# Gate and up projections of an MLP by Strassen's seven block products, with the first weight chunk decoded earlier and parked in DRAM

### What does this kernel compute?

```python
# x: [2048, 512]; 16 heads of 32; MLP width 4096, weights as packed 4-bit codes and a scale per 32
sa, ca, ga, sb, cb, gb = (silu(c) @ wmod) in six parts;  ga, gb: |.| at least 0.25
h = layernorm(x) * (1 + ca) + sa
q, k, v = heads(h @ Wqkv + bqkv)
# linear attention with decay, over blocks of tokens, state S carried from block to block
x = x + ga * (lightning_attn(q, k, v, slopes) @ Wout + bout)
h = layernorm(x) * (1 + cb) + sb
Wg, Wu, Wd = dequant(gate), dequant(up), dequant(down)
gate, up = h @ Wg.T, h @ Wu.T
inter = (tanh(0.79788 * (gate + 0.044715 * gate**3)) * gate * 0.5 + gate * 0.5) * up
out = x + gb * (inter @ Wd.T)
```

### What was edited?

Tokens are halved within a tile of 512, gate's and up's output features by nibble and the 512 inputs into two halves, and the 2x2 block product of weights (A) and tokens (B) is made of seven products instead of eight. A product is 12 matmuls of 256 columns; a quad (two old steps: one tile, 256 features) has seven, 84 matmuls, and 24 of 512 columns for `down`. The sums of token blocks are made on GpSimd in the attention part (`token_sums`), those of weight blocks by `weight_sums` on GpSimd. Each unit of weights is now a whole packed row set (both nibbles), so a chunk has 6 units; the lo parts of weights go from VectorE to GpSimd (`unit_lo`). Partial results are shared: ScalarE copies bank to bank, VectorE adds into banks. Two units of chunk 0 are decoded in each of the attention groups 1 to 3, with their sums, split and written to DRAM (`park`), and all of them are read back into `wa` after the last group's V tiles. In the attention slots the state matmuls are 16 small ones per slot rather than four, and ScalarE's four copies into S are gone. The attention groups and the tiles of a chunk on most engines are unrolled. z's lo part stays on VectorE, behind both halves of z.

```diff
-STEPS = NT * FT
-UNITS = 12
+QUADS = 2 * NT
+UNITS = 6
+GU = 4
+BLK = 7
+A11, A22, A12, S1, S2, S3, S4 = range(BLK)
+B11, B21, B22, T1, T2, T3, T4 = range(BLK)
...
@@ TensorE @@
-            def gate_up(c, par, t, ft, first_steps):
...
+            def product(bank, par, t, a, wblk, hblk, start=False):
+                for m in range(2):
+                    out_ = B[bank][:, m * HT:(m + 1) * HT]
+                    for th in range(2):
+                        at = [gu_at(a, th, m, s_) + wblk * P for s_ in range(2)]
+                        w = [ffw[par][:, o:o + P] for o in at]
+                        h = [h2[:, bass.ds(t * H_TILE + ((s_ * BLK + hblk) * 2 + th) * HT, HT)] for s_ in range(2)]
+                        for k, (ws, hs) in enumerate(((0, 0), (0, 1), (1, 0))):
+                            ins = T_.matmul(out_, w[ws], h[hs], start=start and m == 0 and th == 0 and k == 0,
+                                            stop=False, skip_group_check=True)
+                return ins
+            def gate_up(s, par, t, a, start=False):
+                if not start:
+                    pe.wait_ge(z_done, s * 2 - 1)
+                product(0, par, t, a, A11, B11, start=True).then_inc(m1_mm, 1)
+                if not start:
+                    pe.wait_ge(z_done, s * 2)
+                product(3, par, t, a, S1, T1, start=True).then_inc(m5_mm, 1)
...
+                pe.wait_ge(q_copied, s + 1)
+                product(1, par, t, a, S2, T2).then_inc(m6_mm, 1)
+                product(0, par, t, a, A12, B21)
+                pe.wait_ge(v_copied, s + 1)
+                product(2, par, t, a, S3, T3).then_inc(m7_mm, 1)
+                product(1, par, t, a, S4, B22).then_inc(m3_mm, 1)
+                pe.wait_ge(V_saved, s + 1)
+                product(2, par, t, a, A22, T4).then_inc(m4_mm, 1)
...
+            def chunk(c, par):
+                pe.wait_ge(wlo_done, c * (2 * UNITS) + 2 * GU)
+                s0 = c * QUADS
+                gate_up(s0, par, 0, 0)
+                down(s0 - 1, 1 - par, 1, c * NT - 1)
+                gate_up(s0 + 1, par, 0, 1)
...
@@ ScalarE, one quad @@
+                    act.wait_ge(m1_mm, s + 1)
+                    nc.scalar.copy(B[1], B[0]).then_inc(q_copied, 1)
+                    act.wait_ge(m5_mm, s + 1)
+                    nc.scalar.copy(W_sb, B[3]).then_inc(W_saved, 1)
...
+                    act.wait_ge(m6_mm, s + 1)
+                    nc.scalar.copy(B[2], B[1]).then_inc(v_copied, 1)
+                    act.wait_ge(m7_mm, s + 1)
+                    nc.scalar.copy(V_sb, B[2]).then_inc(V_saved, 1)
... (square and tanh of both halves, unit_hi of the next chunk's unit, z's hi of both halves)
@@ VectorE, one quad @@
+                    if j % 2 == 1 and not (first and j == 1):
+                        accumulate(c * NT + ((j - 3) // 2), (j - 3) // 2 % NT)
+                    if i >= 0 and not last:
...
+                        k += decode(i, wf, base, k)
+                    dve.wait_ge(V_saved, s + 1)
+                    V.tensor_tensor(B[3], B[3], V_sb, ALU.add).then_inc(V_added, 1)
+                    dve.wait_ge(m3_mm, s + 1)
+                    V.tensor_tensor(B[1], B[1], W_sb, ALU.add).then_inc(W_added, 1)
... (u, w and z of both halves, then z's lo of both halves)
@@ GpSimd @@
+            def token_sums(m):
+                pool.wait_ge(hm_done[1], m + 1)
+                b11, b21, b22, t1, t2, t3, t4, b12 = (hc[:, m % 2, j, :] for j in range(8))
+                TT(t3, b22, b12, ALU.subtract)
+                chained(TT(t1, b12, b11, ALU.subtract))
+                chained(TT(t2, b22, t1, ALU.subtract))
+                TT(t4, b21, t2, ALU.subtract).then_inc(ht_done, 1)
+            def weight_sums(w):
+                a21, a11, a22, a12, s1, s2, s3, s4 = (w[:, j * 256:(j + 1) * 256] for j in range(8))
+                TT(s3, a11, a21, ALU.subtract)
+                yield TT(s1, a21, a22, ALU.add)
+                yield TT(s2, s1, a11, ALU.subtract)
+                TT(s4, a12, s2, ALU.subtract).then_inc(ws_done, 1)
+            def unit_lo(c, i, w):
+                for part in range(2):
+                    pool.wait_ge(whi_done, c * (2 * UNITS) + (2 * i + part + 1))
+                    hi, lo = (shaped(unit_part(w, i, part, s_), i) for s_ in range(2))
+                    TT(lo, unit_f32(wf, i, part), hi, ALU.subtract).then_inc(wlo_done, 1)
@@ SyncE @@
+            for i in range(UNITS):
+                if i + 2 < UNITS:
+                    sp.wait_ge(wf_done, i + 1)
+                    load_unit(0, i + 2)
+                park(i)
+            sp.wait_ge(pre_out, 32 * UNITS)
+            sp.wait_ge(v_mm, NCH)
+            sp.wait_ge(xb_done, NCH)
+            sp.dma_start(wa[:, :], w0).then_inc(pre_back, 16)
```

More of the change, by code:

```diff
@@ new lines, in adaln_block_kernel @@
+        whi_pre = wb[:, 16384:18432]
+        ffw = [wa, wb]
+        stage = sb("stage", [P, 2048])
+        pk = [stage[:, i * 1024:i * 1024 + D].bitcast(I32) for i in range(2)]
+        scl = [stage[:, i * 1024 + D:(i + 1) * 1024] for i in range(2)]
+        colsum = [stage[:, j * D:(j + 1) * D] for j in range(2)]
+        idxi = stage[:, 1024:1024 + P].bitcast(I32)
+        mp = sb("mp", [P, 2 * R * KT * C])
+        mask = mp[:, 0:2048]
+        mask_r = mask.rearrange("p (r n) -> p r n", r=R)
@@ L149, in adaln_block_kernel @@
         mcol = sb("mcol", [P, 2, 2, KT])
[L150 to L154, removed]
+        banks = ctx.enter_context(nc.psum_tensor("banks", [P, 8 * 512], F32))
+        B = [banks[:, b * 512:(b + 1) * 512] for b in range(8)]
+        low_banks = banks[:, 0:R * 512]
+        gate_of, up_of = ([banks[:, b * 1024:(b + 1) * 1024].rearrange("p (h m n) -> p h m n", h=2, m=2)[:, :, m, :]
+                           for b in range(2)] for m in range(2))
         in_small, in_wmod0, in_wmod1, in_x0, in_x1, in_x, in_wout = (
@@ new lines, in park @@
+            def park(i):
+                sp.wait_ge(wlo_done, 2 * i + 2)
+                for s_, buf in enumerate((whi_pre, wlo_pre)):
+                    if i < GU:
+                        at = gu_at(0, i // 2, i % 2, s_)
+                        dst = w0.rearrange("p (a n) -> p a n", a=2)[:, :, at:at + BLK * P]
+                    else:
+                        at = dn_at(i - GU, 0, 0)
+                        dst = w0[:, at:at + DN_ELEMS].rearrange("p (b s n) -> p b s n", b=2, s=2)[:, :, s_, :]
+                    n = 2 * BLK * P if i < GU else 2 * D
+                    sp.dma_start(dst, buf[:, 0:n].rearrange("p (a n) -> p a n", a=2)).then_inc(pre_out, 16)
@@ L287, in _, with chained @@
             chain = [1]
-            def ln1_rstd(g, base):
-                pool.wait_ge(stats4_done, g + 1)
[L292 to L297, removed]
+            def chained(ins):
+                chain[0] += 1
+                ins.then_inc(pool_chain, 1)
+                pool.wait_ge(pool_chain, chain[0])
@@ L299, in ln2_rstd, with ln1_rstd @@
+            TT = nc.gpsimd.tensor_tensor
+            def ln1_rstd(g):
+                pool.wait_ge(stats4_done, g + 1)
+                chained(TT(ve4, mv4.rearrange("p (c two) -> p two c", two=2)[:, 1, :], epsc4, ALU.add))
+                TT(rs4, ve4, epow4, ALU.pow).then_inc(rstd4_done, 1)
+            def ln2_rstd(n):
                 pool.wait_ge(stats2_done, n + 1)
-                nc.gpsimd.tensor_tensor(ve, mv[:, 1:2], epsc, ALU.add).then_inc(pool_chain, 1)
-                pool.wait_ge(pool_chain, base + 1)
@@ L302, in ln2_rstd @@
-                nc.gpsimd.tensor_tensor(rs, ve, epow, ALU.pow).then_inc(rstd2_done, 1)
+                chained(TT(ve, mv[:, 1:2], epsc, ALU.add))
+                TT(rs, ve, epow, ALU.pow).then_inc(rstd2_done, 1)
             def add_bias(m):
[L306 to L313, removed]
@@ new lines, in weight_sums, with pre_sums @@
+            def weight_sums(w):
[4 more added lines that the diff above has]
+                TT(s4, a12, s2, ALU.subtract).then_inc(ws_done, 1)
+            def pre_sums(i):
+                pool.wait_ge(wf_done, i + 1)
+                for ins in weight_sums(wf_pre):
+                    chained(ins)
@@ L333, in group @@
-            def group(g, base, first=False, last=False):
-                k = 0
-                if not first:
[L337 to L343, removed]
-                pool.wait_ge(qk_lo, g * 8 + 4)
-                for c in range(GC):
[L346 to L351, removed]
+                chained(TT(qd[:, :].rearrange("p (g i) -> p g i", g=KT), hi, lo, ALU.add))
@@ new lines, in decayed_q, with state, group @@
+                TT(qd[:, :], qd[:, :], qdec[:, :], ALU.mult).then_inc(qd_done, 1)
+            def state(n, c):
+                pool.wait_ge(Sc_done, n + 1)
+                chained(TT(Sd[:, :], Sc[:, c % 2, :], sdec[:, :], ALU.mult))
+                pool.wait_ge(kv_done, n + 1)
+                wait(pool, av_mm, n)
+                TT(Sc[:, (c + 1) % 2, :], Sd[:, :], kv[:, :], ALU.add).then_inc(Sc_done, 1)
```

(253 more changed lines are left out.)

599 lines of the change are left out of this document (254 added, 345 removed).

### Where does the old version spend its time?

One profiled execution on the slowest core, in us unless ns is written; L12 is line 12 of the kernel. 1 busy time (PEld: TensorE's weight loads), 2 busy tenths in 40 slices (PEclk: granted clock), 3 DMA queues, 4 the chain that ended last, 5 costly groups with the idle time before them and its releaser, 6 DMA issues.

```text
span 1326.1 us, 19725 instructions
## 1 busy us (share of the span) xinstructions
PE 1269.5 (96%) x7548; PEld 609.8 (46%) x7548; DVE 847.4 (64%) x1381; ACT 446.1 (34%) x825; POOL 118.3 (9%) x143
## 2 busy tenths in 40 slices
PE   5879999977999999999999999999999999999999
PEld 3355545444444444444444444444444444444444
DVE  7876576778666665666566666666575666564444
ACT  5437373623323322322222222223232322222222
POOL 0452333334000000000000000000000000000000
PEclk9989999979999999999999999999999999999999
DMA  9310000031010101010101001010101010000001
GB/s 329 132 47 3 2 0 0 0 96 49 0 48 0 47 1 47 0 48 1 47 0 48 26 21 42 6 48 0 48 0 47 0 47 0 0 0 1 32 32 63
DMA packets 15142, 45.25 MB, mean 34 GB/s; under 512 B 1520, under 2 KB 1520, under 8 KB 15088
## 3 DMA queue, kind: packets, MB, share of 16 engines
q1 hardware_dynamic: 15088, 44.58, 10.5%
HBM read 40.39 MB, written 4.19 MB: 34 GB/s over the span
## 4 chain that ended last, share of the span: by engine, by line
PE 87%; DVE 7%; ACT 2%; issue 1%; DMA 1%; SPq 0%; DVEq 0%; ACTq 0%
PE low_banks L951 19%; PE low_banks L953 19%; PE low_banks L952 19%; PE bank L951 9%; PE bank L952 9%; PE bank L953 9%; DVE pr L782 2%; PE bank L1072 1%; DMA h<-scales 1%; PE bank L943 1%; PE bank L938 1%; DVE h L707 1%; DVE xint L744 0%; DVE h L637 0%; DMA xs<-x 0%
## 5 line engine op out<-in xcount | busy, mean ns | idle before, releaser
L886 DVE SCALAR_TENSOR_TENSOR mask<-mask,low_banks 128x512 f32<-128x512 f32 x128 | 88.0, 687 | 249.4 <-ACT mask L534 237.7
L951 PE MATMUL low_banks<-h,wa 128*128 (+1 forms) x640 | 243.2, 380 | 2.6 <-DVE h L668 2.6
L952 PE MATMUL low_banks<-h,wa 128*128 (+1 forms) x640 | 243.3, 380 | 0.0
L953 PE MATMUL low_banks<-h,wa 128*128 (+1 forms) x640 | 243.2, 380 | 0.0
L534 ACT ACTIVATE mask<-low_banks 128x512 f32<-128x512 f32 x128 | 76.4, 597 | 373.2 <-PE low_banks L953 373.2
L951 PE MATMUL low_banks<-h,qkv 128*128 (+1 forms) x512 | 194.0, 379 | 0.0
L952 PE MATMUL low_banks<-h,qkv 128*128 (+1 forms) x512 | 194.0, 379 | 0.0
L953 PE MATMUL low_banks<-h,qkv 128*128 (+1 forms) x512 | 194.0, 379 | 0.0
L902 DVE TENSOR_TENSOR pr<-mask,pr 128x512 f16<-128x512 f32 x128 | 88.7, 693 | 94.2 <-ACT pr L548 94.2
L548 ACT CAST pr<-mask 128x512 f16<-128x512 f32 x128 | 79.1, 618 | 130.5 <-DVE mask L899 130.5
L538 ACT ACTIVATE mask<-mask 128x512 f32<-128x512 f32 x128 | 80.6, 630 | 111.8 <-DVE mask L886 111.8
(11 more groups left out here) (142 smaller groups left out, 1595.5 us busy)
## 6 DMA issues: line engine op xcount, KB each, us to landing
stage<-codes SPq DMA_DIRECT2D x16, 768.0 KB
stage<-wmod SPq DMA_DIRECT2D x6, 1024.0 KB, 8.9
stage<-scales SPq DMA_DIRECT2D x8, 768.0 KB
h<-scales SPq DMA_DIRECT2D x8, 768.0 KB
xs<-x SPq DMA_DIRECT2D x4, 1024.0 KB, 8.7
out<-xs SPq DMA_DIRECT2D x16, 256.0 KB, 2.1
h<-wqkv SPq DMA_DIRECT2D x3, 1024.0 KB, 12.1
h<-wout SPq DMA_DIRECT2D x1, 1024.0 KB, 14.4
```

Source lines behind the costliest of these rows:

```text
L886: V.scalar_tensor_tensor(T[b], T[b], 1.0 / GELU_B, B[b][:, :], ALU.add, ALU.mult).then_inc(u_done, 1)
L951: T_.matmul(out_, whi, mhi, start=start, stop=False)
L952: T_.matmul(out_, whi, mlo, start=False, stop=False)
L953: return T_.matmul(out_, wlo, mhi, start=False, stop=stop)
```

### How long did it take before?

| what | value |
|---|---|
| median of 3 runs | 1328.58 us |
| profiled execution, its own time | 1327.94 us |
| its span in the trace | 1326.1 us |
| TensorE busy | 1269.5 us (96%), 7548 matmuls |
| VectorE busy | 847.4 us (64%) |
| ScalarE busy | 446.1 us (34%) |
| GpSimd busy | 118.3 us (9%) |
| chain that ended last | TensorE 87%, VectorE 7% |
| weight load of 128x128 f16 (L951) | mean 98 ns |
| VectorE operation on a PSUM bank, 128x512 f32 (L886, L896) | mean 683 to 687 ns |
| ScalarE operation, 128x512 (L534, L538, L548) | mean 597 to 630 ns |

### What happened to the run time?

Faster: a run takes 5.7% less time than it did.

The changed kernel takes 1253.03 us (median of 4 runs, 1251.98 to 1253.73) against 1328.88 us, a ratio of 0.943 (95% interval 0.941 to 0.945). The forecast was 1242 us.

What follows compares the result with a forecast made beforehand. The prediction took TensorE to bound the MLP. From 1328.6 us it took 83 (quads) and 20 (last attention group), and added 10 (groups 1 and 2) and 6 (gaps): 1242 us, between 1222 and 1275.

Steps and rivals of the forecast that it cites:

- TensorE bounds the MLP, and seven products for eight shorten it: MLP: TensorE is the limit, so a quad falls from 15.5 to 14.2 us and 64 quads save 83 us.
- VectorE, ScalarE and GpSimd keep pace: MLP, per quad: VectorE near 10.7 us plus 1 to 2 from GpSimd's slowdown, GpSimd near 7, all under 14.2 us.
- The loop that was named as the way to a slower kernel: MLP: bank 0 to z and GpSimd's weight sums take 16 us per quad, kernel about 1350 us; slower given 0.07.
- The last attention group gives back 20 us: Last attention group: TensorE, busy 46 of 63 us, loses ten decodes and a DMA wait, about 20 us back.
- Attention groups 1 and 2 lengthen by 5 us each: Attention groups 1 and 2: two more decoded units each, token sums and more GpSimd work, charged 5 us each.
- 6 us for gaps: Allowance for gaps, named after the MLP's chain to z: 6 us added to the kernel's time.
- The matmul term: MLP: matmuls of 256 columns at 0.108 us with the weight load hidden, so 64 quads save 83 us.

### Why was the prediction right, and where it was off?

**TensorE bounds the MLP, and seven products for eight shorten it: right, and this is the main cause of the result.** A quad (one tile of 512 tokens by 256 hidden features) falls from 72 matmuls of 512 columns, 15.53 us, to 84 of 256 columns and 24 of 512, 14.35 us. 64 quads give 75.5 us, the span fell by 74.3 us; attention adds 5.4 us and the MLP's start takes 6.6 us back. TensorE has no gap in the steady MLP. With one more product per quad the quad took 15.66 us, and the kernel 1344.7 us, 91.6 us more and above the 1328.9 us of the kernel before the change. 84 us of that are the 12 matmuls themselves (1.31 us in each of 64 quads), 5.3 us two stalls where a loop goes round. So the product that is saved carries the result.

**The size of that term: off by 8 us.** The forecast took a matmul of 256 columns as 0.108 us, half of a wide one, on the ground that the weight load stays hidden, and so a gain of 83 us. Matmuls of 256 columns start 0.1091 us apart. The 1.3 ns more, on 5376 matmuls, are 7 us, and rounding is the rest. (256 columns more take 215.7 - 109.1 = 106.6 ns more, so by an estimate 2.5 ns per matmul don't depend on its width, and halves pay them twice.) The kernel before the change, with its gate and up matmuls merely cut into halves of 256 columns, showed the same 0.1091 us and took 10.4 us more, about 8 of them from this. A weight load takes 98 ns and stays under the 109 ns, and matmuls of 128 columns, each with its own load, pass in 68 ns apiece in the kernel before. So the load is hardly the limit, but no run changed it alone. The Trainium skill, page "TensorE: Matmul & The Clock Gate", section "Back-to-back issue gap", gives N / 2.4 + 2.5 ns for an isolated matmul, so an estimate of 109.2 ns for 256 columns and 215.8 ns for 512; the trace agrees with both (109.1 and 215.7 ns). The same section puts sustained streams of 512 columns near 131 ns each; here, back to back, they stayed 215.7 ns apart, and the measurement decides.

**VectorE, ScalarE and GpSimd keep pace: right.** z of a quad's first half leaves its banks 2.0 us before the next quad wants them; the forecast said 1.5. VectorE is busy 11.1 us per quad (309.14 us in 400, times 14.35), forecast near 10.7 with 1 to 2 more from GpSimd. GpSimd is busy 3.9 us per quad on average (109.81 in 400), where the forecast had near 7. GpSimd does slow VectorE, but not where the forecast had it, in the integer operations of the decoding: such an operation on 1024 columns takes 694 ns with and without GpSimd's work. Instead z's lo part (z is what `down` reads) takes 1333 ns beside GpSimd's block sums and lo parts, 769 ns when these are cut to a few columns. That kernel took 1252.5 us, the same as the changed one within its spread: the slower VectorE stays inside the slack. The Trainium skill, page "SBUF — State Buffer", section "Who interferes with whom", says that a VectorE instruction with two inputs in SBUF contends with a GpSimd instruction that reads SBUF. z's lo part has two such inputs; the operations with one input in a bank stayed at 684 to 698 ns beside the same GpSimd work, so the trace agrees. The loop that was named as the way to a slower kernel, 16 us per quad, did not form.

**The last attention group gives back 20 us: right in size, its make-up in part by luck.** It went from 83.9 to 63.9 us when most of its decoding and VectorE's wait of 4.5 us for a DMA in its midst were gone. The forecast counted ten decodes as lost; the group keeps two units of twice the size, so of twelve it loses eight. It also took all 20 us as idle time of TensorE. The waits fell by 11.9 us (15.8 to 3.9); the other 8 us fit the clock, which the forecast left out: 0.82 granted from 275 to 323 us before, 1.00 in the group after. By an estimate up to 48 x 0.18 = 8.6 us went to the lower level (1.2 GHz). No run put the decodes back, so what each of decodes and DMA counted for stays open.

**Attention groups 1 and 2 lengthen by 5 us each: near in size, the main cause missed.** They took 5.7 and 6.5 us more, and group 0 2 us, which the forecast left out. It had charged the decoded units, the token sums and more work on GpSimd alike, and not the order of that work. What TensorE waits for there is the decayed q of the second 128 tokens, 4.0 and 3.6 us: GpSimd takes its instructions in the order of the program, and this one stands behind the lo parts of two weight units and four bias additions in a row. Behind both waits the clock falls (0.69 granted from 160 to 165 us, 0.66 from 232 to 237 us). With the bias additions alone moved back, one into each slot of 128 tokens, that wait fell from 7.6 to 0.7 us, the clock stayed at 1.00 in both groups, groups 0 to 2 got 9.1 us back, and the kernel took 1243.7 us, 9.4 us less. About 2.7 us per group remain for the decoding and the sums; they weren't separated.

**6 us for gaps: the size held by luck, the place didn't.** The steady quads have none. The start of the MLP costs 6.6 us instead: in quad 0 no `down` covers the chain to z, so TensorE waits 2.9 us for it and 2.2 us for a modulation, where the kernel before waited 1.6 us, and runs some matmuls behind the waits at the lower clock level (0.66 granted from 321 to 326 us and from 336 to 341 us). In the kernel with the bias additions moved back the waits were the same, the clock there 1.00, and the time from the end of attention on 2.2 us shorter.

The terms add up to a miss of 12 to 13 us: 7.5 us in the quads (75.5 for 83), 2.2 us in groups 1 and 2, 2 us in group 0 and under 1 us at the MLP's start; group 3 was met in size. Between the medians it is 11 us, as they lie 75.9 us apart and the two profiled executions 74.3 us. The matmul term, with 0.108 us for 0.1091, is the step that was mis-sized most.

### What carries over to other kernels?

Where TensorE runs without a gap, dropping one block product in eight pays in full, less a small price for each of the narrower matmuls (1.3 ns here). Take the distance between starts from matmuls of the very width in use, as their number doubles when the width is halved. Put the block sums and splits on engines with room, and check the slack between the last use of a bank and the next product, not their busy shares. When work moves into an engine that runs in order, look at what now stands ahead of the small operation that TensorE needs next: here four additions in the wrong place cost 9 us. Look at the granted clock too before idle time is priced: behind four waits of 2 to 4 us here some matmuls ran at the lower level, and behind two of the same length in another kernel none did.

### What did the runs show that had not been expected?

- A matmul of 256 columns costs 1.3 ns more than half of one with 512, in both kernels in which it was measured (0.1091 against 0.1078 us), although its weight load of 98 ns is shorter than either distance.
- TensorE idled 2.66 us each of the two times the loop over pairs of chunks went round, once the loop's body had 12 more matmuls per quad (5.3 us in all), against 0.3 us in the changed kernel. Behind the first the granted clock was 0.68 from 705 to 710 us, behind the second it stayed at 1.00. The profile names no releaser. In both stretches (700.5 to 704 and 955.6 to 959 us) the only DMA transfers are two of instructions, 0.02 and 0.01 MB, so a fetch of the loop's first instructions is a candidate; but the changed kernel has such a pair at its first turn too (668 to 672 us) and doesn't stop for it, so the cause is open.
- The same waits at the MLP's start, 2.2 and 2.9 us, were followed by a lower clock in the changed kernel (0.66 granted from 321 to 326 us and from 336 to 341 us) and by none in the kernel with the bias additions moved back (1.00 from 308 to 336 us). Why it fell in one and not in the other is open.
- Cutting the state product of a slot from four dense products into 16 small ones on tiles of 32 rows and columns gained next to nothing: 1.08 us for its 32 records in the timeline after, 1.16 us for the eight records before.

```profile
227.67 1.16 PE L1066 MATMUL bank<-qd,S 128*128 128x128 f32 x8
...
307.46 1.08 PE L1220 MATMUL banks<-qd,Sc 32*32 32x128 f32 x32
```
